# Dense stage of a two-layer GNN kernel: single fp32 matmuls for the gates, and the new-gate PSUM bank as the place of tanh, gate product and difference

## The diff under test

In the dense stage each gate product becomes one fp32 matmul of the unsplit weight (now kept in a tensor of its own) with the unsplit state; the four matmuls of the readout gate become two in fp32. The high and low halves of the features and states, with their ACT copies and their DVE and POOL subtractions, are gone. Tanh, the product (z - 1) * n and their reading by the last difference now use the PSUM bank of the new gate in place of SBUF tensors, so that bank is free for the next unit of the same parity when the state is written, no longer when tanh is done. The edge steps keep their split products.

```diff
@@ -122,7 +122,7 @@
         Wj = sb("Wj", [128, D])
         Wih_part = sb("Wih_part", [128, 2, 3, D], part)
         Whh_part = sb("Whh_part", [128, 2, 3, D], part)
-        Wi_part = sb("Wi_part", [128, 2, D], part)
+        Whh = sb("Whh", [128, 3, D])
         bias_i = sb("bias_i", [128, 3])
         bias_h = sb("bias_h", [128, 3])
         bias_g = sb("bias_g", [128, 3])
@@ -167,10 +167,6 @@
         H = arena[:, E:2 * E]
 
 
-        with nc.sbuf_tensor("parts", [128, 6 * LANES, T], part) as parts:
-            Fh, Fl = parts[:, 0:2 * LANES, :], parts[:, 2 * LANES:4 * LANES, :]
-            Hh, Hl = parts[:, 4 * LANES:5 * LANES, :], parts[:, 5 * LANES:6 * LANES, :]
-
         with nc.sbuf_tensor("work_front", [128, WORK - 4 * T], f32), \
                 nc.sbuf_tensor("step_parts", [128, 4, T], part) as step_parts:
             own_high, own_low, sum_high, sum_low = (step_parts[:, i, :] for i in range(4))
@@ -459,12 +449,6 @@
         TABLE_AT = {0: (0,), 1: (1,), 7: (2,), 8: (3,), 9: (4,), 10: (5,), GU - 1: (6, 7, 8, 9)}
         assert sum(len(c) for c in TABLE_AT.values()) == TB
 
-        def state_low(eng, ops, g, q):
-
-            s, l = q // LANES, q % LANES
-            eng.wait_ge(d_high, g * (2 * LANES) + (q + 1))
-            ops.tensor_tensor(Hl[:, l, :], Hd[:, l, :], Hh[:, l, :], ALU.subtract).then_inc(d_low[s], 1)
-
         def step_own_low(eng, ops, t, i):
 
             eng.wait_ge(b_own_high, i + (t * ET + 1))
@@ -756,9 +740,6 @@
             def group(g, par, last, table=None, k=0):
                 for q in range(GU):
                     s, l = q // LANES, q % LANES
-                    if 3 <= q < 3 + LANES:
-                        state_low(pool, p, g, q - 3)
-
                     need(pool, d_h, g * GU + (q - 1))
                     pool.wait_ge(d_z, unit(g, s, l))
                     p.tensor_tensor(Keep[:, l % 2, :], Zg[:, l % 2, :],
@@ -943,8 +924,7 @@
                 chain(v.tensor_scalar(amat[:, i, :], headmask[:], acol[:, i:i + 1], None, ALU.mult))
 
             for whole, high, low in ((Wih[:, :, :], Wih_part[:, 0, :, :], Wih_part[:, 1, :, :]),
-                                     (Whh[:, :, :], Whh_part[:, 0, :, :], Whh_part[:, 1, :, :]),
-                                     (Wi[:, 1, :], Wi_part[:, 0, :], Wi_part[:, 1, :])):
+                                     (Whh[:, :, :], Whh_part[:, 0, :, :], Whh_part[:, 1, :, :])):
                 chain(v.tensor_copy(high, whole))
                 chain(v.tensor_tensor(low, whole, high, ALU.subtract))
             dve.sem_inc(parts_ready, 1)
@@ -984,8 +964,6 @@
                             dense_stats(g + 1, 1 - par, s * LANES + l - STATS_AT)
                         if NORM_AT <= s * LANES + l < NORM_AT + LANES and not last:
                             dense_norm(g + 1, 1 - par, s * LANES + l - NORM_AT)
-                        if s == 2 and l == 3 and not last:
-                            feature_low(g + 1, 1 - par, 0)
                 finish_unit(g, par, STEPS - 1, LANES - 1)
                 for l in range(LANES):
                     b = l % 2
@@ -997,8 +975,6 @@
                                            in1=Gt[:, b, :], op0=ALU.add, op1=ALU.mult).then_inc(d_q, 1)
                     if l >= 1:
                         residual(g, par, l - 1)
-                    if l < 3 and not last:
-                        feature_low(g + 1, 1 - par, l + 1)
                     if l == 2 and isinstance(g, int) and g == 0:
                         slot_columns()
 
@@ -1013,9 +989,6 @@
             def dense_unit(g, par, s, l):
                 q = s * LANES + l
                 b = l % 2
-                if LANES <= q - 3 < 2 * LANES:
-                    state_low(dve, v, g, q - 3)
-
                 dve.wait_ge(d_mm, mm_count(g, s, l, 2))
                 dve.wait_ge(d_r, unit(g, s, l))
                 v.scalar_tensor_tensor(out=banks[3 * b + 2][:, 0:T], in0=banks[3 * b + 2][:, 0:T], scalar=bias_h[:, 2:3],
@@ -1028,21 +1001,12 @@
 
                 dve.wait_ge(d_z, unit(g, s, l))
                 dve.wait_ge(d_n, unit(g, s, l))
-                v.scalar_tensor_tensor(out=Take[:, b, :], in0=Zg[:, b, :], scalar=1.0, in1=Ng[:, b, :],
+                new_bank = banks[3 * b + 2][:, 0:T]
+                v.scalar_tensor_tensor(out=new_bank, in0=Zg[:, b, :], scalar=1.0, in1=new_bank,
                                        op0=ALU.subtract, op1=ALU.mult).then_inc(d_take, 1)
                 dve.wait_ge(d_take, unit(g, s, l))
                 dve.wait_ge(d_keep, unit(g, s, l))
-                v.tensor_tensor(Hd[:, l, :], Keep[:, b, :], Take[:, b, :], ALU.subtract).then_inc(d_h, 1)
-
-            def feature_low(g, par, l):
-
-                lane_no = par * LANES + l
-                dve.wait_ge(d_feat, lane(g, l))
-                v.tensor_tensor(Fl[:, lane_no, :], Fd[:, lane_no, :], Fh[:, lane_no, :],
-                                ALU.subtract).then_inc(d_feat_low, 1)
-
-            for l in range(LANES):
-                feature_low(0, 0, l)
+                v.tensor_tensor(Hd[:, l, :], Keep[:, b, :], new_bank, ALU.subtract).then_inc(d_h, 1)
 
             chain(v.tensor_copy(bet_part[:, 0, :], bet12[:]))
             chain(v.tensor_tensor(bet_rest[:, 0, :], bet12[:], bet_part[:, 0, :], ALU.subtract))
@@ -1267,22 +1231,17 @@
             def feature_copy(g, par, l):
 
                 act.wait_ge(d_x_turned, lane(g, l))
-                a.activation(Fh[:, par * LANES + l, :], banks[6][:, 0:T], ACT.Relu).then_inc(d_feat_high, 1)
                 a.activation(Fd[:, par * LANES + l, :], banks[6][:, 0:T], ACT.Relu).then_inc(d_feat, 1)
 
             def tanh_of(g, s, l):
                 b = l % 2
                 act.wait_ge(d_m, unit(g, s, l))
-                a.activation(Ng[:, b, :], banks[3 * b + 2][:, 0:T], ACT.Tanh, bias=bias_i[:, 2:3]).then_inc(d_n, 1)
+                new_bank = banks[3 * b + 2][:, 0:T]
+                a.activation(new_bank, new_bank, ACT.Tanh, bias=bias_i[:, 2:3]).then_inc(d_n, 1)
 
             def dense_unit(g, par, s, l):
                 b = l % 2
                 q = s * LANES + l
-                if 3 <= q < 3 + 2 * LANES:
-
-                    before = (q - 3) % LANES
-                    act.wait_ge(d_h, g * GU + (q - 2))
-                    a.activation(Hh[:, before, :], Hd[:, before, :], ACT.Copy).then_inc(d_high, 1)
                 if s >= 1:
 
                     i = (s - 1) * LANES + l
@@ -1475,11 +1434,11 @@
                         q = s * LANES + l
                         b = l % 2
                         if s == 0:
-                            pe.wait_ge(d_feat_high, lane(g, l))
-                            high, low = Fh[:, par * LANES + l, :], Fl[:, par * LANES + l, :]
+                            pe.wait_ge(d_feat, lane(g, l))
+                            state = Fd[:, par * LANES + l, :]
                         else:
-                            pe.wait_ge(d_high, g * 8 + ((s - 1) * LANES + l + 1))
-                            high, low = Hh[:, l, :], Hl[:, l, :]
+                            pe.wait_ge(d_h, unit(g, s - 1, l))
+                            state = Hd[:, l, :]
 
                             i = (s - 1) * LANES + l
                             if i == 0:
@@ -1487,21 +1446,14 @@
                             else:
                                 pe.wait_ge(d_h_copied, g * 8 + i)
                             turn_out(Hd[:, l, :]).then_inc(d_h_turned, 1)
-                        for k, (used, from_readout) in enumerate(((d_r, d_gate), (d_z, d_q), (d_n, d_n))):
+                        for k, (used, from_readout) in enumerate(((d_r, d_gate), (d_z, d_q), (d_h, d_h))):
 
                             if q >= 2 or k == 2:
                                 need(pe, used, g * GU + (q - 1))
                             else:
                                 need(pe, from_readout, g * LANES + (l - 1))
                             out_bank = banks[3 * b + k][:, 0:T]
-                            m.matmul(out_bank, Whh_part[:, 0, k, :], high, start=True, stop=False)
-                            m.matmul(out_bank, Whh_part[:, 1, k, :], high, start=False, stop=False)
-                            if k == 0:
-                                if s == 0:
-                                    pe.wait_ge(d_feat_low, lane(g, l))
-                                else:
-                                    pe.wait_ge(d_low[s - 1], lane(g, l))
-                            m.matmul(out_bank, Whh_part[:, 0, k, :], low, start=False, stop=True).then_inc(d_mm, 1)
+                            m.matmul(out_bank, Whh[:, k, :], state, start=True, stop=True).then_inc(d_mm, 1)
                         if q == 0 and not (isinstance(g, int) and g == 0):
                             readout_rows(g - 1, LANES - 1)
                         if s == STEPS - 1 and l >= 2 and not last:
@@ -1514,10 +1466,8 @@
                     else:
                         pe.wait_ge(d_r, g * GU + (GU - 1 + l))
```

(8 more changed lines are left out.)

## What the kernel has to compute

```python
def _gru_cell(a, h, W_ih, b_ih, W_hh, b_hh):
    gi = a @ W_ih.T + b_ih
    gh = h @ W_hh.T + b_hh
    ir, iz, in_ = jnp.split(gi, 3, axis=1)
    hr, hz, hn = jnp.split(gh, 3, axis=1)
    r = jax.nn.sigmoid(ir + hr)
    z = jax.nn.sigmoid(iz + hz)
    n = jnp.tanh(in_ + r * hn)
    return (1.0 - z) * n + z * h
...
h = jnp.maximum(_layernorm(x, axis=-1), 0.0)
for _ in range(STEPS):          # 3
    ...
    h = _gru_cell(a, h, W_ih, b_ih, W_hh, b_hh)
gate = jax.nn.sigmoid(jnp.concatenate([h, features], axis=1) @ i_w.T + i_b)
return gate * (h @ j_w.T + j_b)  # added to x
```

## The kernel as it stood

| | before |
|---|---|
| median of 3 runs | 2850.95 us (2843.1 to 2851.4) |
| profiled execution, span | 2851.2 us |
| PE busy | 2158.0 us (76%) |
| DVE busy | 2276.1 us (80%) |
| ACT busy | 1353.5 us (47%) |
| POOL busy | 1918.2 us (67%) |
| 200 to 1500 us (dense stage): PE, DVE, ACT, POOL busy | 1015.1, 1128.6, 810.6, 903.2 of 1300 us |
| granted PE clock in that stretch | 0.94 of full speed |

### Profiler output for the unedited kernel

The page is one execution under the profiler, slowest core; times in us unless marked ns, Lnnn a source line. Parts: engine busy times, 40 slices in busy tenths (PEclk is TensorE's granted clock), DMA queues, the critical chain, the costliest instruction groups (busy, mean ns, idle before and its releaser), DMA issues. The chain is left out here.

```text
span 2851.2 us, 39448 instructions
## 1 busy us (share of the span) xinstructions
PE 2158.0 (76%) x8534; PEld 1451.6 (51%) x8534; DVE 2276.1 (80%) x3764; ACT 1353.5 (47%) x2329; POOL 1918.2 (67%) x1753
## 2 busy tenths in 40 slices
PE   5887777877787777778784565555997999687886
PEld 3655555555555555555562333333664566444553
DVE  6887888888888888888883777775997899566664
ACT  4665656566665666656672232322554344222222
POOL 4456777677776777767755777765774776477775
PEclk9999999999999999999996666667998999888998
DMA  3435434443343333333332434431221222111111
GB/s 111 123 116 101 98 101 117 110 110 103 94 115 112 112 104 97 112 112 112 108 94 85 114 110 115 112 105 38 57 57 45 49 60 57 40 40 49 47 49 42
DMA packets 263790, 251.76 MB, mean 88 GB/s; under 512 B 67113, under 2 KB 203330, under 8 KB 263739
## 3 DMA queue, kind: packets, MB, share of 16 engines
q1 hardware_dynamic: 203490, 206.22, 25.5%
q0 software_dynamic: 59200, 44.60, 7.2%
q10 hardware_dynamic: 1048, 0.40, 0.1%
HBM read 84.79 MB, written 166.80 MB: 88 GB/s over the span
## 5 line engine op out<-in xcount | busy, mean ns | idle before, releaser
L764 POOL TENSOR_TENSOR arena<-arena 128x500 f32<-128x500 f32 x300 | 381.1, 1271 | 383.3 <-ACT arena L1300 310.5
L1504 PE MATMUL bank<-parts,Whh_part 128*128 128x500 f32 x900 | 390.1, 433 | 237.4 <-DVE parts L466 179.1
L858 POOL DMA_INDIRECT work<-h_rows,row_stage x300 | 402.6, 1342 | 139.7 <-POOL row_stage L855 71.1
L1497 PE MATMUL bank<-parts,Whh_part 128*128 128x500 f32 x900 | 391.8, 435 | 36.0 <-ACT arena L1276 35.5
L1498 PE MATMUL bank<-parts,Whh_part 128*128 128x500 f32 x900 | 364.2, 405 | 0.0
L1504 PEld LDWEIGHTS bank<-parts,Whh_part 128*128 128x128 f32 x900 | 179.5, 199 | 348.2 <-DVE parts L466 218.1
L1035 DVE TENSOR_TENSOR arena<-arena 128x500 f32<-128x500 f32 x300 | 279.8, 933 | 85.8 <-POOL arena L764 76.3
L811 POOL DMA_INDIRECT arena<-h_rows,row_stage x200 | 256.5, 1283 | 93.7 <-issue 49.0
L1031 DVE SCALAR_TENSOR_TENSOR arena<-arena 128x500 f32<-128x500 f32 x300 | 309.2, 1031 | 2.3 <-ACT arena L1276 0.6
L1300 ACT ACTIVATE arena<-bank,bias_g 128x500 f32<-128x500 f32 x300 | 204.0, 680 | 191.3 <-POOL arena L764 66.8
L1613 PE MATMUL bank<-work,Wet 128*128 128x500 f32 x600 | 273.8, 600 | 24.1 <-DVE work L1176 24.1
(11 more groups left out here) (197 smaller groups left out, 5192.6 us busy)
## 6 DMA issues: line engine op xcount, KB each, us to landing
h_rows<-arena SPq DMA_DIRECT2D x100, 448.0 KB
h_rows<-arena SPq DMA_DIRECT2D x200, 224.0 KB
arena<-in_x SPq DMA_DIRECT2D x100, 224.0 KB
out<-arena SPq DMA_DIRECT2D x100, 224.0 KB
h_rows<-work SPq DMA_DIRECT2D x75, 224.0 KB
work<-slot_type SPq DMA_DIRECT2D x25, 250.0 KB, 4.2
work<-slot_dst SPq DMA_DIRECT2D x24, 250.5 KB, 3.5
h_rows<-zero_rows SPq DMA_DIRECT2D x25, 224.0 KB
```

Source lines behind the costliest of these rows:

```text
L764: p.tensor_tensor(Keep[:, l % 2, :], Zg[:, l % 2, :], Fd[:, par * LANES + l, :] if s == 0 else Hd[:, l, :], ALU.mult).then_inc(d_keep, 1)
L858: p.indirect_dma_start(HG[:, b, j * D:(j + 1) * D], None, h_rows[t], bass.IndirectOffsetOnAxis(ap=row_stage[:, b, 0, j:j + 1], axis=0),).t ...
L1497: m.matmul(out_bank, Whh_part[:, 0, k, :], high, start=True, stop=False)
L1504: m.matmul(out_bank, Whh_part[:, 0, k, :], low, start=False, stop=True).then_inc(d_mm, 1)
```

## Expected

No engine alone bounded the dense stage, but a loop between PE and DVE. Waits out against PE time in gave 55.6 us a group, units plus readouts 56; 55.7 taken, 3.4 less, times 25: 2766 us, between 2690 and 2835.

## Measured

The edit saved 2.7% of the run time.

The changed kernel took 2772.88 us (median of 4 runs, 2770.57 to 2774.61) beside 2851.18 us before: a ratio of 0.9726, 95% interval 0.9711 to 0.9741, 78 us less.

The account below looks back on a forecast made before the run.

Parts of the forecast that it names:

- The loop: Dense stage: third gate's matmul (about 1.1 us) and three DVE operations (2.2 us), 3.3 to 3.5 us a unit, 4.2 when normalising.
- The first sum: Dense stage, per group: 9.5 us of PE's low-half waits out, 5.4 and 0.6 us of fp32 time in: minus 3.5 us.
- the second: Dense stage, per group: twelve units at the closed loop's pace make 45 us, the readouts 11 us: 56 us.
- The two sums: Dense-stage group time reckoned by waits out against PE time in, 55.6 us, and by units plus readouts, 56 us.
- The other side: Dense stage: DVE's late state costs PE 0.5 us a unit, 6 us a group against 3.5 won; slower, chance 0.09.
- The rival: Dense stage: state late behind normalisation, no other PE wait shortened; group 61.6 us, kernel 2913 us; chance of slower 0.09.

## Looking back

### Why the prediction was right in its number, and wrong in its reasons

**The main cause.** In the changed kernel the gain hangs on the PSUM operands: DVE's last two operations of a unit (the gate product (z - 1) * n and the difference that gives the new state) no longer read both operands from SBUF, and so are no longer held up beside POOL. With the operands put back in SBUF, and the fp32 products and the wait kept, the kernel took 2842.5 us, only 0.4% below before; so, by the ratios, the operands are worth 67 us of the 78. With the products left split they are worth 145 us: the PSUM placement with its wait took 2732.4 us against 2854.6 before (ratio 0.9582), the same wait with the operands in SBUF 2879.3 us, and the busy time of the two operations fell by 144 us between these two. With fp32 products it fell by about 35 us, where the kernel fell by 67; what makes the rest was not isolated.

The fp32 products are another way to a gain, not a part of this one. They alone, with neither the placement nor its wait, took 2759.9 us, 95 us below before. Added to the placement they lost 41 us, and the placement added to them lost 18 us, since it brings the wait with it (83 us for the wait, 67 back for the operands).

In the trace of before, the gate product's duration has a median of 668 ns and a maximum of 4490, and in the changed kernel 300 of 300 lie between 662 and 684. Of the two operations' 600 runs in before, 169 took over 800 ns, and every one of these overlapped a POOL instruction. (Overlap alone is not enough: 325 of the other 431 overlapped one too and kept their time.) In the changed kernel 385 of the 600 overlapped one too, and none took over 684 ns: it is not that POOL had gone quiet. That it is the shared use of SBUF is read from this and from the pairs in the timeline (a difference of 1.61 us that ends 0.5 us after POOL's subtraction). The Trainium skill says on its page "SBUF — State Buffer", section "Who interferes with whom", that a DVE instruction with two SBUF inputs contends with a GpSimd instruction that reads SBUF, and one with at most one SBUF input outside the two-port modes does not; the runs agree on both, with 4490 ns at most for two such inputs and 684 ns for one.

**The loop: right.** The prediction said that the new wait, for the finished state instead of tanh, closes a loop of the third gate's matmul and three DVE operations, 3.3 to 3.5 us a unit, 4.2 us where a unit also normalises. Measured: 3.32 us and, for the first three units that normalise, 5.8, 4.2 and 4.2 us in one group and 5.8, 3.9 and 3.7 in another. The 56 us a group that it summed to came out at 55.60.

**The first sum: right by accident.** It took the 9.5 us a group that PE idled for low halves as what their removal gives, and 6 us of PE time as the price of fp32: minus 3.5 us. Both terms were too large. Leaving the low halves out and nothing else gave 5.5 us a group, not 9.5: other waits took part of it, for tanh and for normalised rows. And fp32 cost 1.6 us a group against the same kernel with split products and no low halves, not 6; in this difference the ACT copies that fp32 spares are counted too. Two more terms were left out: the new wait costs 3.1 us a group with fp32 products and operands in SBUF (83 us in all; about 25 us with split ones), and the PSUM operands give 2.8 back. Minus 5.5, plus 1.6, plus 3.1, minus 2.8 come, up to rounding, to the minus 3.5 that was measured. That it is also the minus 3.5 that was forecast is luck.

**The step that failed.** The wait for a low half was put down to the low half, at its full length. The longest such wait of a group came from elsewhere, as the kernel before shows:

```profile
595.67 2.95 POOL L644 TENSOR_TENSOR rstd<-mom,minus_half 125x16 f32<-125x16 f32 x1
...
598.61 1.23 POOL L764 TENSOR_TENSOR arena<-arena 128x500 f32<-128x500 f32 x1
599.94 0.68 DVE L1035 TENSOR_TENSOR arena<-arena 128x500 f32<-128x500 f32 x1 [3.19 <-POOL arena L764]
...
600.53 3.12 DVE L931 TENSOR_SCALAR arena<-arena,mean,rstd 125x128 f32<-125x128 f32 x4
...
603.58 0.67 DVE L466 TENSOR_TENSOR parts<-arena,parts 128x500 fp32r<-128x500 f32 x1
...
604.30 0.79 PE L1504 MATMUL bank<-parts,Whh_part 128*128 128x500 f32 x1 [5.99 <-DVE parts L466]
```

POOL's inverse root of 2.95 us keeps back POOL's product for this unit, DVE waits 3.19 us for that product, then normalises for 3.12 us, and only then makes the low half, in 0.67 us. PE's 5.99 us are put down to the last of these. With the low halves left out and nothing else, this unit took 8.4 us, where it took 8.7 before. And with the PSUM placement alone, every subtraction still made, a group came down by 5.4 us, as much as by leaving the low halves out. So much of that time lay in the lateness of DVE and POOL, to which the subtractions add but which they do not make by themselves. (The wait row itself is a poor measure of this: it fell from 175.5 to 65.2 us in 1100 us with the placement, but also to 60.9 us with the wait alone, in a kernel slower than before, where PE waited for the state instead.)

The prediction saw the two slow DVE operations and priced them at 0.5 us a unit, which is 6 us a group, but only as time off DVE: the first sum has no term for them, and the second sets them at their undisturbed length without asking what that is worth. They sat on the path from one unit's state to the next unit's product. The two sums that agreed at 56 us were no check of one another, since the first had neither this term nor the wait. What each part does alone, 95 and 122 us, adds up to 217 us; together they give 78. Much of what they take away is the same: with the placement in, taking the low halves out gives 32 us more, where it gives about 140 us by itself.

**Fp32 against three float32r matmuls.** A product issues in 0.84 us against 0.69 us; that was read rightly. Its price depends on where it lies. In a unit bound by the loop only the third gate's product is in it, and the unit goes from 3.17 us (split products, PSUM placement, no low halves) to 3.32 us, 0.15 us, where the sum had charged 0.45 us. Between these two kernels, fp32 in place of float32r took a group from 52.85 to 55.60 us. The traces show where: the eleven distances between a group's unit starts add up to 38.9 and 39.2 us, but from the last unit's start to the next group's first it is 14.3 and 16.8 us. There the readouts and the next group's first products lie, and PE has no slack: in the changed kernel it is busy 16.00 of the 16 us from 638 us on. Without the PSUM placement the pair shows the same 2.5 us (14.1 to 16.5). So fp32 costs its PE time where PE works without a break, and next to nothing where a unit waits for DVE.

**The other side.** The rival had PE waiting 0.5 us a unit with nothing gained elsewhere, 2913 us. The kernel nearest to that, fp32 with the wait and operands in SBUF, took 2842.5 us, still 0.4% below before. In the changed kernel PE did wait, 102.0 us in 1200, but the clock did not fall: 0.98 of full speed granted from 200 to 1300 us against 0.94 before.

### What to carry to other kernels

When a DVE operation has a mean well above its median, look at what POOL runs beside it, and try one operand in PSUM before taking work away; count in what the bank's longer use makes others wait. A wait names the last thing that came, not its cause: follow the producer back, and change its lateness alone before pricing the removal of the product. And do not judge a change by one wait row: idle time moves to the next wait. Two improvements that free the same slack are to be timed apart as well as together; here either alone beats the pair.

### What the runs showed of the hardware

- One fp32 matmul of 500 columns issues in 0.84 us at full clock and leaves two records; one in float32r takes 0.23 us. The Trainium skill's page "FP8 and Floating Point Precision", section "TensorE Precision Notes", gives four passes for true fp32; the ratio of 3.7 is close to that.
- DVE's hold-up can far outlast one POOL instruction: an operation with a median of 668 ns took up to 4490 ns. In the kernel before one that began at 575.15 us took 2.70 us, until 577.85, past two POOL operations that ran back to back beside it (574.84 to 576.12 and 576.06 to 577.31); the one of 4490 ns ran beside four. POOL's low-half subtraction takes 1235 to 1284 ns with the PSUM placement, and 1.73 us beside a held-up DVE operation in the kernel before.
- Four DVE normalisations of 125x128, each with a single SBUF tensor as input, still varied from 1.11 us to 4.11 us for the four, also with the PSUM placement. In the changed kernel 62 of the 400 took over 800 ns, and all 62 overlapped a POOL instruction, an indirect DMA or a tensor operation; which of the two holds them up was not isolated.
